# PixArt-like two-layer attention block on one core: queries and self keys projected two batches at a time, modulations with the conditioning stationary

## The chip, the cores and the metric

The kernel runs on one core of one Trainium2 chip. The metric is the device time of one execution in microseconds, as the median of the runs. TensorE's granted clock has two levels, 2.4 and 1.2 GHz, shown as 1.0 and 0.5.

## What is computed

Eight batches of 112 tokens with 256 channels go through a cross attention over 375 context tokens (layer 0), then through a self attention, a second cross attention over the same context, and an MLP with 1,024 hidden channels (layer 1). All attentions have 16 heads of 16 channels. A conditioning vector per batch gives scales, shifts and gates.

```python
xq  = ada_ln(x, silu(c) @ Wss_q);  xkv = ada_ln(ctx, silu(c) @ Wss_kv)
x   = x + (mha(xq @ Wq + bq, split(xkv @ Wkv + bkv)) @ Wp + bp)                 # attention 0..7
m   = silu(c) @ ada_w + ada_b        # shift, scale, gate for the self attention and for the MLP
h   = layer_norm(x) * (1 + scale_msa) + shift_msa
x   = x + gate_msa * (mha(h @ qkv_w + qkv_b) @ self_o_w + self_o_b)             # attention 8..15
h   = layer_norm(x, g, b)
x   = x + (mha(h @ q_w + q_b, split(ctx @ kv_w + kv_b)) @ cross_o_w + cross_o_b) # attention 16..23
h   = layer_norm(x) * (1 + scale_mlp) + shift_mlp
x   = x + gate_mlp * (gelu(h @ w1 + b1) @ w2 + b2)
```

## The kernel before

Every engine works through a list written out by hand in the source, in that order. A token is a letter, a number and sometimes a step: `F3.5@0` is the sixth piece of F for attention 3, into PSUM bank 0 of six. Attentions are numbered 0 to 7 (cross, layer 0), 8 to 15 (self), 16 to 23 (cross, layer 1); 24 to 31 stand for the MLP's inputs. Engines wait for each other only by semaphores, and each is strictly in order, so a token that waits holds up everything behind it on its engine.

One attention goes like this. L (VectorE, GpSimd) normalises the tokens, X (TensorE) transposes them and ScalarE applies the modulation into one of three `x_t` tiles. Q, and Z for the keys of a self attention, project them (four products of 112 columns in float32, each of which the chip executes as two instructions); ScalarE copies the result into one of two `job_full` tiles, GpSimd splits it into three bfloat16 parts in four steps (`split_job`), and SyncE writes the parts with six DMAs into the query stack (`load_job`; five slots of one batch) or into the self key stack (three slots). The context goes through s, R and n (statistics, root, normalisation), T (transposes), K (keys, split in the same way by ScalarE, VectorE and GpSimd, and written by six DMAs into one of four key stacks) and V (values).

Then F computes the scores once to find each row's maximum on VectorE (16 pieces for a cross attention, 4 for a self attention), C splits the maxima into three bfloat16 parts, N transposes them, and a DMA on ScalarE's queue (token m, `load_maxima`) writes them into the query stack as three more rows of the contraction. S computes the scores again, transposed and with the maxima subtracted, in units of four heads and 125 keys (12 units for a cross, 4 for a self attention); ScalarE exponentiates each unit into a ring of six `prob` tiles; P multiplies with the values, 24 instructions for three units, in four column groups side by side, 17 columns each. O copies the sums, 1, 2 and 3 (transpose, normalise, transpose, output projection, residual) close the attention. D and E are the MLP.

At the start H transposes the conditioning, G the biases; M0 and M1 compute the modulations of the context and of layer 0's queries, A0 those of layer 1, A1 its gates. M and A0 have the weights stationary (128 columns) and the conditioning moving (8 columns); VectorE adds the biases straight from PSUM. B multiplies the value biases through the output weights.

The order before starts like this on TensorE (its end of the first stage is `A0 N0 A1 K2 K2.1 S0`), and VectorE's starts `H0 s0 M0 n0`. The functions that matter are `modulation` (L451), `ada_modulation` (L464), `projection` (L533), `first_scores` (L556), `scores_t` (L584), `split_job` (L1137), `load_keys` (L1259) and `load_job` (L1270). Lines of the profile: L460, L473, L478 modulations; L542 projections; L553 self values; L566, L573 F; L601 S; L621 P; L658, L669 MLP; L805, L1142 to L1148 the split of a job; L1268, L1287 the copies.

## Time and profile before

| | |
|---|---|
| runs, us | 447.21, 447.20, 443.02; median 447.2 |
| the profiled execution | 444.01 us, of which the span from first to last instruction is 441.9 |
| mean granted clock | 0.992 |
| busy in the span | TensorE 94%, VectorE 59%, ScalarE 54%, GpSimd 51% |
| DMA | 48.86 MB in 67,264 packets, 31,639 of them under 512 B |

Busy times are sums of instruction durations in the span; an instruction of TensorE that waits after its weights are loaded counts as busy in part, since the ends of matmuls are modelled. The chain that ended last is followed back from the last instruction; its pieces give the pitch at which instructions of one kind follow each other.

### The profile page before, as it was taken

What the parts mean: (1) busy time and instruction counts of PE and PEld (TensorE: products, weight loads), DVE (VectorE), ACT (ScalarE), POOL (GpSimd) and SP (SyncE); (2) the same over time, 40 slices, a digit from 0 to 9 for tenths busy, and PEclk for the clock granted to TensorE, in tenths of its full rate; (3) what the DMA queues carried; (4) which work ended last, traced back from release to release, by engine and by line L of the source; (5) the groups of instructions that cost most, each with busy time, mean ns of one, the idle gap of its engine ahead of it and who ended that gap; (6) DMA issues with size and microseconds to landing.
All of it is one profiled execution on the core that took longest, in us unless ns stands there. A gap on an engine that the chain in (4) does not pass through costs nothing.

```text
span 441.9 us, 12460 instructions
## 1 busy us (share of the span) xinstructions
PE 416.8 (94%) x4449; PEld 315.8 (71%) x4449; DVE 261.9 (59%) x695; ACT 238.0 (54%) x542; POOL 225.5 (51%) x385
## 2 busy tenths in 40 slices
PE   3896999999999899999999999999999999999996
PEld 3684755688767777667777787667767777789984
DVE  4476669854876477983658413688899736211111
ACT  1264143578654664467666684557465667823320
POOL 7786961058865787264303487857711601483000
PEclk9999889999999999999999999999999999999999
DMA  8999998005789537816315164564630420300000
GB/s 232 188 218 262 228 198 202 5 18 134 158 207 214 122 77 153 186 42 163 77 37 108 49 132 109 138 146 80 140 78 5 98 44 4 85 13 10 22 21 21
DMA packets 67264, 48.86 MB, mean 111 GB/s; under 512 B 31639, under 2 KB 63905, under 8 KB 67193
## 3 DMA queue, kind: packets, MB, share of 16 engines
q1 hardware_dynamic: 65864, 47.78, 48.2%
q8 instruction: 37, 0.61, 0.6%
q10 hardware_dynamic: 1340, 0.29, 0.3%
q14 instruction: 23, 0.18, 0.2%
HBM read 17.27 MB, written 0.93 MB: 41 GB/s over the span
## 4 chain that ended last, share of the span: by engine, by line
PE 84%; DMA 6%; DVE 3%; issue 2%; POOL 2%; SPq 2%; ACT 1%; ACTq 0%; POOLq 0%; DVEq 0%
PE bank L601 12%; PE bank L621 11%; PE bank L566 10%; PE bank L510 8%; PE bank L521 8%; PE bank L669 6%; PE bank L542 6%; PE bank L658 6%; PE bank L647 5%; DMA q_stack<-nm_t 4%; PE bank L635 2%; PE bank L499 2%; PE bank L530 2%; PE bank L553 1%; DMA weights<-in_L_xcond_Wp_dram 1%
## 5 line engine op out<-in xcount | busy, mean ns | idle before, releaser
L735 ACT ACTIVATE prob<-bank 125x448 f32<-125x448 f32 (+1 forms) x224 | 112.6, 544 | 42.4 <-PE bank L601 40.9
L934 DVE TENSOR_REDUCE nmax<-bank 112x1 f32<-112x375 f32 x256 | 120.6, 538 | 21.7 <-PE bank L566 21.4
L566 PE MATMUL bank<-k_stack,q_stack 96*128 96x375 bf16 x256 | 61.0, 322 | 3.2 <-issue 1.1
L601 PE MATMUL bank<-q_stack,k_stack 99*128 99x112 bf16 x768 | 59.8, 213 | 4.3 <-DMA q_stack<-nm_t 3.8
L601 PEld LDWEIGHTS bank<-q_stack,k_stack 99*128 99x128 bf16 x768 | 44.3, 98 | 22.8 <-ACT prob L735 7.4
L621 PE MATMUL bank<-prob,v_tokens 125*17 125x112 f32 x1536 | 49.3, 261 | 0.1
L1127 POOL TENSOR_SCALAR x_norm<-x_tokens,x_mv,x_rstd 112x256 f32<-112x256 f32 x32 | 39.5, 1233 | 6.2 <-PE bank L530 2.9
L621 PEld LDWEIGHTS bank<-prob,v_tokens 125*17 125x17 f32 x1536 | 33.0, 97 | 12.2 <-issue 5.4
L1121 POOL TENSOR_SCALAR x_veps<-x_mv 112x1 f32<-112x1 f32 x32 | 7.4, 230 | 66.8 <-DVE x_mv L927 65.4
L773 ACT ACTIVATE k_parts<-bank,bias_channels 128x375 bf16<-128x375 f32 x32 | 18.4, 576 | 41.4 <-PE bank L510 41.4
L566 PEld LDWEIGHTS bank<-k_stack,q_stack 96*128 96x128 bf16 x256 | 22.7, 97 | 17.8 <-issue 11.1
L964 DVE SCALAR_TENSOR_TENSOR k_rest<-bank,bias_channels,k_parts 128x375 f32<-128x375 f32 x32 | 19.3, 605 | 24.8 <-ACT k_parts L773 24.6
L1133 POOL CAST k_parts<-k_rest 128x375 bf16<-128x375 f32 x32 | 15.9, 497 | 33.8 <-DVE k_rest L964 33.8
L669 PE MATMUL bank<-late_space,k_stack 128*112 128x256 f32 x128 | 28.5, 381 | 0.6 <-ACT k_stack L822 0.6
L1135 POOL TENSOR_TENSOR k_parts<-k_rest,k_parts 128x375 bf16<-128x375 f32 x32 | 27.3, 852 | 2.6
L1008 DVE TENSOR_TENSOR k_stack<-bank,k_stack 112x256 f32<-112x256 f32 x8 | 3.4, 425 | 41.9 <-PE bank L669 41.9
L1142 POOL CAST job_part<-job_full 128x224 bf16<-128x224 f32 x32 | 11.8, 370 | 30.7 <-DMA q_stack<-job_part 15.0
L822 ACT ACTIVATE k_stack<-bank,bias_channels 128x224 f32<-128x224 f32 x32 | 14.3, 447 | 23.8 <-PE bank L658 23.8
L669 PEld LDWEIGHTS bank<-late_space,k_stack 128*112 128x112 f32 x128 | 22.3, 177 | 6.0 <-issue 0.9
L805 ACT ACTIVATE job_full<-bank,bias_channels 128x112 f32<-128x112 f32 x64 | 19.2, 351 | 13.5 <-PE bank L542 12.3
L658 PE MATMUL bank<-weights,late_space 128*128 128x224 f32 x128 | 25.8, 354 | 0.0
L510 PE MATMUL bank<-ctx_t,weights 128*128 128x375 f32 x64 | 24.8, 531 | 0.9 <-ACT ctx_t L762 0.8
(128 smaller groups left out, 788.6 us busy)
## 6 DMA issues: line engine op xcount, KB each, us to landing
k_stack<-k_parts SPq DMA_DIRECT2D x96, 187.5 KB, 4.3
q_stack<-job_part SPq DMA_DIRECT2D x144, 56.0 KB, 2.5
ctx_tokens<-in_ctx_dram SPq DMA_DIRECT2D x16, 336.0 KB
k_self_stack<-job_part SPq DMA_DIRECT2D x48, 56.0 KB, 2.1
late_space<-in_L_xcond_mlp_w_dram SPq DMA_DIRECT2D x4, 512.0 KB, 6.1
late_space<-in_L_xcond_ada_w_dram SPq DMA_DIRECT2D x2, 768.0 KB, 6.1
gate_self<-gate_rows SPq DMA_DIRECT2D x8, 112.0 KB, 3.0
k_stack<-gate_rows SPq DMA_DIRECT2D x1, 896.0 KB, 5.3
```

Source lines behind the costliest of these rows:

```text
L510: last = pe.matmul(bank[:, 0:L], w[:, c, n * P:(n + 1) * P], sh.ct[CI[i] % 2][:, c, :], start=c == 0, stop=c == CH - 1)
L521: last = pe.matmul(bank[0:KT, (t % 2) * C:(t % 2 + 1) * C], sh.ct[CI[i] % 2][:, c, t * KT:(t + 1) * KT], sh.wkv[i // B][:, c, C:2 * C], st ...
L542: last = pe.matmul(bank[:, m * T:(m + 1) * T], sh.wq[i // B][:, c, at + m * P:at + (m + 1) * P], xt[:, c, :], start=c == 0, stop=c == CH - 1)
L566: last = pe.matmul(bank[:, 0:L], sh.q[0:DEEP, slot, k * T:k * T + P], sh.k_st[CI[i] % N_KST][0:DEEP, k, 0:L], start=True, stop=True)
L601: last = pe.matmul(sh.score_t[n % 2][:, j * T:(j + 1) * T], stored, sh.q[:, POS[i] % N_Q, h * T:(h + 1) * T], start=True, stop=True)
L621: last = pe.matmul(pv[32 * j:32 * j + D + 1, a * T:(a + 1) * T], v, sh.prob[(UNIT0[i] + u) % N_PROB][0:rows, j * T:(j + 1) * T], start=t = ...
L658: last = pe.matmul(bank[:, 0:2 * T], sh.w1[:, c, m * P:(m + 1) * P], sh.xtm[:, c, 2 * p * T:2 * (p + 1) * T], start=c == 0, stop=c == CH - 1)
L669: last = pe.matmul(bank[0:T, 0:C], sh.hid[p % 2][:, m, j * T:(j + 1) * T], sh.w2[:, m, :], start=m == 0, stop=m == NH - 1)
L735: act.activation(sh.prob[n % N_PROB][0:rows, :], sh.score_t[n % 2][0:rows, 0:GH * T], ACT.Exp, scale=SCALE).then_inc(sg.exp_done, 1)
L934: dve.tensor_reduce(nmax[:, k:k + 1], bank[0:T, 0:L], AX_X, ALU.max, negate=True).then_inc(free, 1)
L1127: pool.tensor_scalar(sh.xn[j][:, :], sh.x[:, b, :], sh.mv[:, j, 0:1], sh.rstd[:, j:j + 1], ALU.subtract, ALU.mult).then_inc(sg.xn_done, 1)
L1135: pool.tensor_tensor(kp[:, 2, n, :], sh.kr[:, n, :], kp[:, 1, n, :], ALU.subtract).then_inc(sg.split_done, 1)
```

## The change

Queries and self keys are projected for two neighbouring batches at once: `x_t`, `job_full`, `job_rest` and `job_part` hold 2 x 112 columns, a projection waits for both X and has 224 columns, and each of the six DMAs writes both batches' columns of the stack, side by side per head. There are 12 Q and 4 Z in place of 24 and 8. There is one `job_full`/`job_part` in place of two, two `x_t`, three query slots of a pair, two self key slots of a pair, three key stacks in place of four, and eight `prob` tiles in place of six.

M and A have the conditioning stationary (8 columns in each of four column groups, two for A1) and the weights moving (128 or 256 columns). Their results have the batches on partitions; VectorE copies them to SBUF (`rows_copied`), new tokens J0, J1 and J2 transpose them back on TensorE, and VectorE adds the biases then. The gates are 64 partitions of which two groups of eight are used, and are written to DRAM with two DMAs. Loaded biases, conditioning and copied rows lie in `prob` tiles, gates in the modulation weights' space. ScalarE issues the nine late bias rows after its read of H0. The lists of all engines are written anew; the diff shows parts of them.

```diff
--- before.py
+++ after.py
-N_KST, N_V, N_Q, N_SELF, N_PROB, N_XT, N_CTX, N_GATE, N_BANK = 4, 3, 5, 3, 6, 3, 3, 2, 6
-SEQ = [0, 1, 3, 2, 8, 4, 9, 10, 5, 11, 16, 6, 12, 7, 17, 14, 13, 18, 19, 15, 20, 21, 22, 23]
+N_KST, N_V, N_SV, N_PROB, N_CTX, N_GATE, N_BANK, N_Q, N_SELF, N_XT, N_JOB = 3, 3, 3, 8, 3, 2, 6, 3, 2, 2, 1
+SEQ = [0, 1, 3, 2, 9, 8, 4, 11, 5, 6, 10, 7, 12, 13, 17, 16, 15, 14, 18, 19, 21, 20, 22, 23]
...
-H0@0 G0@1 M0@2 G1@3 T0@4 T0.1@5 K0@1 K0.1@0 M1@2 V0@3 X0@4 T1@5 T1.1@1 X1@0 V0.1@2 Q0@3 Q1@4 K1@0 K1.1@5 X3@2 V1@1
-Q3@3 V1.1@4 T2@0 T2.1@2 X2@5 T3@1 T3.1@3 B0@4 Q2@0 F0@5 X4@2 F0.1@1 F0.2@4 F0.3@3 F0.4@0 F0.5@5 F0.6@1 F0.7@2 F0.8@4
-F0.9@3 F0.10@0 F0.11@5 F0.12@1 F0.13@2 F0.14@4 K3@3 K3.1@0 F0.15@5 V3@1 V3.1@2 A0@4 N0@3 A1@5 K2@0 K2.1@1 S0 S0.1 F1@2
...
+H0@0 G0@1 M0@2 J0@3 G1@4 T0@5 T0.1@0 K0@2 K0.1@1 M1@3 V0@4 J1@5 V0.1@0 X1@2 X0@3 T1@1 T1.1@5 Q0@4 K1@0 K1.1@2 V1@3
+V1.1@1 X3@5 X2@4 Q2@0 T3@2 T3.1@3 B0@1 T2@5 T2.1@4 V3@0 K3@2 F0@3 F0.1@5 F0.2@1 F0.3@4 F0.4@0 F0.5@3 F0.6@5 F0.7@1
+F0.8@4 F0.9@0 F0.10@3 K3.1@5 F0.11@1 F0.12@4 F0.13@0 F0.14@3 F0.15@1 A0@4 V3.1@0 A1@3 N0@1 J2@2 K2@0 S0 S0.1 F1@5
+F1.1@1 F1.2@4 F1.3@2 S0.2 S0.3 F1.4@5 S0.4 P0@1 S0.5 S0.6 F1.5@4 F1.6@2 F1.7@5 F1.8@0 S0.7 P0.1 S0.8 S0.9 F1.9@4
+F1.10@2 F1.11@5 F1.12@0 S0.10 P0.2 S0.11 F1.13@4 F1.14@2 P0.3 F1.15@5 K2.1@0 10@4 V2@1 20@2 V2.1@5 N1@4 30@1 T4@2
...
+F4.5@3 F4.6@4 F4.7@5 Q10@2 S9 S9.1 F4.8@1 F4.9@0 F4.10@3 F4.11@4 F4.12@5 F4.13@2 F4.14@1 S9.2 F4.15@0 S9.3 P9@3 N8@4
+P9.1 W10@5 19@2 Z10@1 29@3 N4@0 F5@4 F5.1@5 F5.2@2 F5.3@0 F5.4@1 S8 S8.1 F5.5@3 F5.6@4 F5.7@5 F5.8@2 S8.2 F5.9@0 S8.3
+P8@1 F5.10@3 P8.1 S4 S4.1 F5.11@4 F5.12@5 18@2 S4.2 F5.13@1 F5.14@0 S4.3 F5.15@3 39@4 28@2 P4@5 Q6@1 S4.4 S4.5 V6.1@2
+38@0 P4.1 S4.6 S4.7 F11@3 F11.1@4 F11.2@1 F11.3@2 S4.8 T17@0 S4.9 T17.1@3 P4.2 S4.10 S4.11 K17@4 P4.3 N11@1 K17.1@0
...
+N21@5 F20.2@1 F20.3@3 X23@2 F20.4@0 F20.5@5 F20.6@4 F20.7@1 F20.8@3 F20.9@2 Q22@0 S21 S21.1 F20.10@5 F20.11@4 F20.12@1
+F20.13@3 F20.14@2 F20.15@0 V20.1@5 S21.2 S21.3 T23@4 T23.1@1 V22@3 P21@5 K23@2 K23.1@0 N20@4 S21.4 S21.5 V22.1@1 218@3
+F22@2 F22.1@4 F22.2@0 S21.6 F22.3@1 F22.4@2 P21.1 S21.7 S21.8 F22.5@4 F22.6@3 F22.7@0 F22.8@1 S21.9 F22.9@2 F22.10@4
+P21.2 S21.10 S21.11 F22.11@3 F22.12@0 F22.13@1 F22.14@2 S20 F22.15@4 P21.3 S20.1 S20.2 V23@3 P20@0 N22@1 S20.3 S20.4
+V23.1@2 S20.5 119@4 318@3 S20.6 P20.1 S20.7 S20.8 F23@1 F23.1@2 F23.2@4 F23.3@5 S20.9 F23.4@3 F23.5@1 P20.2 S20.10
...
+def pair(i):
+
+    return i - i % 2
+
+XT_ORDER = list(dict.fromkeys(pair(p) for p in LN_ORDER if p < NA))
-JOBS = [(kind, p, 0) for p in XT_ORDER for kind in ("Q", "Z")[:1 if cross(p) else 2]]
+Q_ORDER = list(dict.fromkeys(pair(i) for i in SEQ))
+Q_AT = {i: k for k, i in enumerate(Q_ORDER)}
+JOBS = [(kind, p, 0) for p in sorted(XT_ORDER, key=lambda p: max(LN_AT[p], LN_AT[p + 1])) for kind in ("Q", "Z")[:1 if cross(p) else 2]]
...
+    sh.prob = [sb(f"prob{i}", [P, GH * T]) for i in range(N_PROB)]
...
-    sh.gates = sb("gates", [B, 2, C])
+
+    sh.gates = z[0:64, 0:C]
+    sh.mod_rows = [sh.prob[-3][:, 0:P], z[:, C:2 * C]]
-    sh.v_self = sb("v_self", [T, N_SELF, H, D + 1])
-    sh.prob = [sb(f"prob{i}", [P, GH * T]) for i in range(N_PROB)]
+    sh.v_self = sb("v_self", [T, N_SV, H, D + 1])
-    sh.rows, sh.rows_p = sb("bias_loaded", [N_ROWS, P]), sb("bias_ordered", [N_ROWS, P])
+    sh.rows, sh.rows_p = sh.prob[-1][0:N_ROWS, 0:P], sh.prob[-1][0:N_ROWS, P:2 * P]
-    sh.cond, sh.silu_t = sb("cond", [B, C]), sb("silu_t", [P, CH, B])
+    sh.cond, sh.silu_t = sh.prob[-2][0:B, 0:C], sb("silu_t", [P, CH, B])
-    sh.xt = [sb(f"x_t{i}", [P, CH, T]) for i in range(N_XT)]
-    sh.full = [sb(f"job_full{i}", [P, CH, T]) for i in range(2)]
-    sh.rest = sb("job_rest", [P, CH, T])
-    sh.part = [sb(f"job_part{i}", [P, 3, CH, T], BF16) for i in range(2)]
+    sh.xt = [sb(f"x_t{i}", [P, CH, 2 * T]) for i in range(N_XT)]
+    sh.full = [sb(f"job_full{i}", [P, CH, 2 * T]) for i in range(N_JOB)]
+    sh.rest = sb("job_rest", [P, CH, 2 * T])
+    sh.part = [sb(f"job_part{i}", [P, 3, CH, 2 * T], BF16) for i in range(N_JOB)]
...
-        for m in range(2):
-            for k in range(CH):
-                o = (m * CH + k) * B
-                for kk in range(CH):
-                    last = pe.matmul(bank[:, o:o + B], sh.wss[:, g, kk, m * C + k * P:m * C + (k + 1) * P], sh.silu_t[:, kk, :],
-                                     start=kk == 0, stop=kk == CH - 1)
+        for kk in range(CH):
+            for j in range(2 * CH):
+                last = pe.matmul(bank[32 * j:32 * j + B, 0:P], sh.silu_t[:, kk, :], sh.wss[:, g, kk, j * P:(j + 1) * P],
+                                 start=kk == 0, stop=kk == CH - 1)
...
-        if f[1] == 0:
-            for m in range(4):
-                for k in range(CH):
-                    o = (m * CH + k) * B
-                    for kk in range(CH):
-                        last = pe.matmul(bank[:, o:o + B], sh.wada[:, kk, ADA_PART[m] + k * P:ADA_PART[m] + (k + 1) * P],
-                                         sh.silu_t[:, kk, :], start=kk == 0, stop=kk == CH - 1)
-        else:
-            for g in range(2):
-                for kk in range(CH):
-                    last = pe.matmul(bank[0:B, g * C:(g + 1) * C], sh.silu_t[:, kk, :], sh.wada[:, kk, ADA_GATE[g]:ADA_GATE[g] + C],
+        for kk in range(CH):
+            if f[1] == 0:
+                for m in range(4):
+                    last = pe.matmul(bank[32 * m:32 * m + B, 0:C], sh.silu_t[:, kk, :], sh.wada[:, kk, ADA_PART[m]:ADA_PART[m] + C],
                                      start=kk == 0, stop=kk == CH - 1)
+            else:
+                for g in range(2):
+                    last = pe.matmul(bank[32 * g:32 * g + B, 0:C], sh.silu_t[:, kk, :], sh.wada[:, kk, ADA_GATE[g]:ADA_GATE[g] + C],
+                                     start=kk == 0, stop=kk == CH - 1)
+        last.then_inc(sg.filled, 1)
+
+    def modulation_transposed(f):
+        source = ("M", f[1], 0) if f[1] < 2 else ("A", 0, 0)
+        wait_read(pe, sg, source)
+        bank = take(f)
+        for k in range(1 if f[1] < 2 else CH):
+            last = pe.transpose(bank[:, k * P:(k + 1) * P], sh.mod_rows[f[1] // 2][:, k * P:(k + 1) * P], sh.ident[:, :])
...
-        wait_read(pe, sg, ("X", i, 0))
+        wait_read(pe, sg, ("X", i, 0), ("X", i + 1, 0))
-                last = pe.matmul(bank[:, m * T:(m + 1) * T], sh.wq[i // B][:, c, at + m * P:at + (m + 1) * P], xt[:, c, :],
+                last = pe.matmul(bank[:, 2 * m * T:2 * (m + 1) * T], sh.wq[i // B][:, c, at + m * P:at + (m + 1) * P], xt[:, c, :],
...
-        j = JOB_NO["Q", i, 0]
-        pe.wait_ge(sg.job_in[j % 2], 16 * NTERM * (j // 2 + 1))
-        slot = POS[i] % N_Q
+        j = JOB_NO["Q", pair(i), 0]
+        pe.wait_ge(sg.job_in[j % N_JOB], 16 * NTERM * (j // N_JOB + 1))
+        slot = Q_AT[pair(i)] % N_Q
-            bank = take(f)
-            last = pe.matmul(bank[:, 0:L], sh.q[0:DEEP, slot, k * T:k * T + P], sh.k_st[CI[i] % N_KST][0:DEEP, k, 0:L], start=True, stop=True)
+            bank, o = take(f), column(i, k)
+            last = pe.matmul(bank[:, 0:L], sh.q[0:DEEP, slot, o:o + P], sh.k_st[CI[i] % N_KST][0:DEEP, k, 0:L], start=True, stop=True)
...
-                    wait_read(act, sg, ("M", 0, 0))
+                    wait_read(act, sg, ("J", 0, 0))
...
-            if i < NA and XT_AT[i] >= N_XT:
-                o = XT_ORDER[XT_AT[i] - N_XT]
-                wait_filled(act, sg, ("Q", o, 0), *([] if cross(o) else [("Z", o, 0), ("W", o, 0)]))
+            if i < NA and XT_AT[pair(i)] >= N_XT:
+                o = XT_ORDER[XT_AT[pair(i)] - N_XT]
+                wait_filled(act, sg, ("Q", o, 0), *([] if cross(o) else [("Z", o, 0), ("W", o, 0), ("W", o + 1, 0)]))
-                wait_read(act, sg, (("M", 1, 0), ("A", 0, 0), ("G", 1, 0), ("A", 0, 0))[i // B])
+                wait_read(act, sg, (("J", 1, 0), ("J", 2, 0), ("G", 1, 0), ("J", 2, 0))[i // B])
...
-            if j >= 2:
-                act.wait_ge(sg.job_step, 4 * (job_split_no(JOBS[j - 2]) + 1))
+            if j >= N_JOB:
+                act.wait_ge(sg.job_step, 4 * (job_split_no(JOBS[j - N_JOB]) + 1))
-                last = act.activation(sh.full[j % 2][:, m, :], bank[:, m * T:(m + 1) * T], ACT.Identity, bias=sh.bias[:, 1, row:row + 1])
+                last = act.activation(sh.full[j % N_JOB][:, m, :], bank[:, 2 * m * T:2 * (m + 1) * T], ACT.Identity, bias=sh.bias[:, 1, row:row + 1])
...
-    load_rows(act, sh, sg.rows_late_in, ins, ROWS[2:])
...
+        if kind == "H":
+            load_rows(act, sh, sg.rows_late_in, ins, ROWS[2:])
...
+    def rows_copied(f):
+        wait_filled(dve, sg, f)
+        if f == ("M", 1, 0):
+            wait_filled(dve, sg, ("J", 0, 0))
+        elif f[0] == "A":
+            wait_filled(dve, sg, ("M", 0, 0), ("M", 1, 0))
+        rows = sh.mod_rows[f[0] == "A"]
+        dve.tensor_copy(rows, sh.bank[BANK[f]][:, 0:rows.shape[1]]).then_inc(sg.free[BANK[f]], 1)
...
+    def gates(f):
+        wait_filled(dve, sg, f, ("M", 0, 0), ("M", 1, 0))
+        dve.wait_ge(sg.bgate_in, 32)
+        dve.tensor_tensor(sh.gates, sh.bank[BANK[f]][0:64, 0:C], sh.bgate, ALU.add).then_inc(sg.free[BANK[f]], 1)
...
-        full, part = sh.full[j % 2], sh.part[j % 2]
+        full, part = sh.full[j % N_JOB], sh.part[j % N_JOB]
         wait_read(pool, sg, f)
-        wait(pool, sg.job_in[j % 2], 16 * NTERM * (j // 2))
+        wait(pool, sg.job_in[j % N_JOB], 16 * NTERM * (j // N_JOB))
...
-            wait_filled(sp, sg, ("M", 0, 0), ("M", 1, 0), ("A", 0, 0), ("A", 1, 0))
+            wait_filled(sp, sg, ("M", 0, 0), ("M", 1, 0), ("A", 0, 0), ("A", 1, 0), ("J", 2, 0))
+            sp.wait_ge(sg.gate_dram, 32)
...
-            dest, terms = sh.q[:, POS[i] % N_Q, :], TERMS_Q
-            if POS[i] >= N_Q:
-                o = SEQ[POS[i] - N_Q]
-                sp.wait_ge(sg.st_psum, UNIT0[o] + units(o))
+            dest, terms, at, order, ring = sh.q, TERMS_Q, Q_AT, Q_ORDER, N_Q
...
+        if at[i] >= ring:
+            o = order[at[i] - ring]
+            sp.wait_ge(sg.st_psum, max(UNIT0[x] + units(x) for x in (o, o + 1)))
-            sp.dma_start(dest[t:DEEP:NTERM, 0:H * T].rearrange("d (h x) -> d h x", h=HC),
-                         sh.part[j % 2][:, w, :, :]).then_inc(sg.job_in[j % 2], 16)
+            sp.dma_start(dest[t:DEEP:NTERM, at[i] % ring, 0:2 * H * T].rearrange("d (h x) -> d h x", h=HC),
+                         sh.part[j % N_JOB][:, w, :, :]).then_inc(sg.job_in[j % N_JOB], 16)
...
-            sp.dma_start(gate_rows, sh.gates[:, :, :]).then_inc(sg.gate_dram, 16)
+            for g in range(2):
+                sp.dma_start(gate_rows[:, g, :], sh.gates[32 * g:32 * g + B, :]).then_inc(sg.gate_dram, 16)
...
-H0 s0 M0 n0 L1 L0 K0 s1 K0.1 n1 M1 L3 s2 s3 L2 n2 K1 L4 K1.1 n3 s4 B0 F0 F0.1 F0.2 F0.3 F0.4 F0.5 F0.6 F0.7 F0.8 F0.9
...
+H0 M0 J0 s0 n0 L1 L0 K0 s1 M1 K0.1 J1 n1 L3 L2 s2 s3 K1 K1.1 n3 n2 s4 B0 F0 F0.1 F0.2 F0.3 F0.4 F0.5 F0.6 F0.7 F0.8
...
+t0 R0 t1 r0 L1 L0 w0 K0 R1 K0.1 L3 L2 Q0 R3 R2 t2 K1 Q2 R4 K1.1 b3 b0 w1 t4 t3 o0 b2 K3 b1 K3.1 R5 K2 R6 K2.1 L8 K4
+K4.1 R7 L9 L4 K5 K5.1 L5 Q8 w2 b8 K6 b5 b9 b4 Z8 L11 K6.1 L6 Q4 b6 L7 b7 L10 K7 K7.1 Q10 Z10 Q6 b11 b10 K17 K17.1 L12
+L17 b17 b12 L13 L16 b16 Q12 L14 K16 Z12 L18 K16.1 b13 b18 Q16 K18 L19 K18.1 b19 L15 Q14 K19 Z14 K19.1 L20 K21 b20 Q18
+K21.1 b15 b14 L25 L24 L21 b21 Q20 L22 b22 K20 K20.1 K22 K22.1 L23 b23 Q22 K23 K23.1 L26 L27 L29 L28 L30 b28 b25 L31
...
+l0 c0 l2 h0 l3 l19 l1 c1 o1 o2 h3 l4 l20 c3 c2 l5 l10 l12 K0 l21 l7 c4 l22 Q0 l13 c5 c6 l14 Q2 K1 l6 l8 o3 K3 l9 l11
+G0 K2 g9 g8 c7 l15 K4 c17 l16 K5 c16 Q8 l17 Z8 K6 c18 Q4 l18 Q10 Z10 g11 g10 c19 Q6 K7 g12 K17 Q12 c21 g13 c20 Z12 K16
+Q16 c22 K18 Q14 c23 Z14 g15 g14 Q18 K19 K21 Q20 K20 K22 Q22 K23 m0 y1 y0 y2 y3 y5 y4 y7 y6
```

## Rows read from the trace of the kernel before

**Rows 1.** Page, part 1: busy us, share of the span, instructions of each engine

```profile
PE 416.8 (94%) x4449; PEld 315.8 (71%) x4449; DVE 261.9 (59%) x695; ACT 238.0 (54%) x542; POOL 225.5 (51%) x385
```

**Rows 2.** Windows: stretch; length, busy us (instructions) per engine, PEclk, DMA share, GB/s

```profile
12.30:39.70 27.40, 23.59 (x124) 18.47 (x125) 14.92 (x50) 14.07 (x32) 20.37 (x34) 1.00 1.01 218
39.70:61.30 21.60, 20.51 (x87) 12.74 (x88) 14.32 (x41) 3.48 (x7) 18.24 (x30) 0.84 0.96 219
61.30:381.80 320.50, 312.75 (x3926) 232.10 (x3925) 217.80 (x565) 200.54 (x459) 162.46 (x274) 1.00 0.48 105
```

**Rows 3.** Chain that ended last, pieces: start us, length us, what (instructions)

```profile
7.30 3.60 PE bank L460 x16
...
30.15 6.40 DMA weights<-in_L_xcond_Wp_dram
...
37.71 0.88 PE bank L542 x8
...
50.37 4.29 PE bank L473 x32
...
54.88 3.51 PE bank L478 x8
...
58.40 3.35 PE bank L510 x8
...
64.23 0.70 PE bank L621 x24
...
73.75 4.07 DMA q_stack<-nm_t
...
134.50 1.73 PE bank L521 x8
...
137.74 7.04 DMA q_stack<-nm_t
...
168.15 2.59 PE bank L510 x8
...
278.81 0.70 issue
...
398.59 6.07 PE bank L658 x32
```

**Rows 4.** Windows of 1 us within the A stage, columns as in rows 2

```profile
51.00:52.00 1.00, 1.00 (x11) 1.00 (x11) 0.23 (x1) 0.00 (x0) 0.85 (x3) 1.00 1.14 193
...
54.00:55.00 1.00, 1.00 (x6) 0.79 (x6) 0.30 (x4) 0.00 (x0) 1.00 (x2) 0.50 0.72 151
```

**Rows 5.** Timeline, front: start, us, engine, line, operation [idle before, releaser]

```profile
4.56 0.32 ACTq L856 DMA_DIRECT2D bias_loaded<-in_L_xcond_mlp_b_dram  x1
...
19.24 1.84 PE L460 MATMUL bank<-silu_t,late_space 128*128 128x8 f32 x16
...
40.07 6.91 DVE L934 TENSOR_REDUCE nmax<-bank 112x1 f32<-112x375 f32 x15
...
55.27 0.88 ACTq L842 DMA_DIRECT2D q_stack<-nm_t  x1
...
81.01 0.41 PEld L601 LDWEIGHTS bank<-q_stack,k_stack 99*128 99x128 bf16 x8 [0.18 <-issue]
```

**Rows 6.** Groups of GpSimd by form: busy us, mean ns; idle before, releasers

```profile
L1135 POOL TENSOR_TENSOR k_parts<-k_rest,k_parts 128x375 bf16<-128x375 f32 x32 | 27.3, 852 | 2.6
...
L1144 POOL TENSOR_TENSOR job_rest<-job_full,job_part 128x224 f32<-128x224 f32 x32 | 19.6, 613 | 2.6
...
L1142 POOL CAST job_part<-job_full 128x224 bf16<-128x224 f32 x32 | 11.8, 370 | 30.7 <-DMA q_stack<-job_part 15.0 <-ACT job_full L805 14.1 <-DMA k_self_stack<-job_part 1.0
```

**Rows 7.** Group of ScalarE that reads 224 columns, columns as in rows 6

```profile
L822 ACT ACTIVATE k_stack<-bank,bias_channels 128x224 f32<-128x224 f32 x32 | 14.3, 447 | 23.8 <-PE bank L658 23.8
```

**Rows 8.** Timeline of SyncE's queue and GpSimd around one query copy, from 270 us

```profile
270.40 3.77 SPq L1287 DMA_DIRECT2D q_stack<-job_part  x6
...
275.69 0.37 POOL L1142 CAST job_part<-job_full 128x224 bf16<-128x224 f32 x1 [1.42 <-DMA q_stack<-job_part]
```

More of the change, by code:

```diff
@@ L265, in place, with column @@
     return h % HC * CH + h // HC
+def column(i, h):
+    return (2 * h + i % 2) * T
 def wait(eng, sem, count):
@@ L397, in signals @@
     sg.k_in = [sems.new(f"k_in{s}") for s in range(N_KST)]
-    sg.job_in = [sems.new(f"job_in{s}") for s in range(2)]
+    sg.job_in = [sems.new(f"job_in{s}") for s in range(N_JOB)]
     sg.nm_in = [sems.new(f"nm_in{s}") for s in range(2)]
@@ L870, in silu @@
         dve.memset(sh.warm[:, :], 0.0).then_inc(sg.free[BANK[f]], 1)
-    def modulation(f, out, first, source, row):
-        bank = sh.bank[BANK[f]]
-        for m in range(len(out)):
-            o = (first + m) * CH * B
-            bias = source[:, row[m]:row[m] + CH].rearrange("p (k o) -> p k o", o=1).broadcast_to([P, CH, B])
-            last = dve.scalar_tensor_tensor(sh.mod[:, out[m], :, :], bank[:, o:o + CH * B].rearrange("p (k b) -> p k b", b=B), MODS[out[m]], bias,
+    def rows_copied(f):
[6 more added lines that the diff above has]
+        dve.tensor_copy(rows, sh.bank[BANK[f]][:, 0:rows.shape[1]]).then_inc(sg.free[BANK[f]], 1)
```

278 lines of the change are left out of this document (133 added, 145 removed).

## Prediction

> **What bounds the kernel now.** I read the page's busy shares first [rows 1]: TensorE is busy for 416.8 of 441.9 us (94%). The kernel is bound by TensorE, so the first question on each edit is how much TensorE time it removes, and the second whether something else waits there anyway. The windows by stretch [rows 2] say where TensorE is not full: from 12.3 to 39.7 us it is busy 23.59 of 27.4 us with the DMA engines at a share of 1.01, so the front is set by loads and by chains between engines. From 61.3 to 381.8 us, the steady part, it is busy 312.75 of 320.5 us. That includes short matmuls that wait for a bank or an exponential, so I also price the written order by the back-to-back pitch of each kind of token in the chain that ended last [rows 3]: 0.70 us for the 24 instructions of a value group, 1.73 for eight products 256 columns wide, 2.59 for a batch's keys, 0.9 for a projection, and so on. By that sum some 297 us of work lie between S0 and D0, so roughly 24 us of the steady part are handshakes and waits. The longest kind is the copy of a batch's row maxima, which its S units wait for: 4.07 us in one piece of the chain and 7.04 in another, where key copies were in flight.
>
> **Projections (Q, Z).** Before there are 24 Q and 8 Z, each eight instructions with 112 columns, 0.88 us [rows 3], up to 0.96 in other pieces of the same chain; I take 0.90, in sum 28.8 us. After there are 12 + 4, each eight instructions with 224 columns. The nearest row is the MLP's 128x224 product, 32 instructions in 6.07 us [rows 3], so 1.52 for eight and 24.3 in all. **4.5 us less**. If the wide ones cost twice the narrow ones it would be 0; the MLP row excludes that, since weight loads of the same 128x128 shape stand in it.
>
> **Modulations (M, A).** Before: 3.60 us for M0, 1.84 for M1, 4.29 for A0 and 3.51 for A1 [rows 3, 5], 13.2 in sum. After, the conditioning (8 columns) is the stationary side and four column groups stand side by side. The nearest row is the value group, also four column groups: 24 instructions with 112 columns in 0.70 us. Scaled by count and columns, each M takes 16/24 x 128/112 x 0.70 = 0.53, A0 16/24 x 256/112 x 0.70 = 1.07, A1 (two groups) about 1.0. The new transposes J are four instructions, 0.5 us by the 128-wide transposes of the same chain. Sum 3.6 us, **9.6 less**. Were the groups to run one after another, each at the 0.216 us of a 256-column product, A0 would take 3.5 and A1 1.7, and the saving would be some 6.
>
> The Trainium skill (TensorEngine Tiling (Array Packing), Key Properties) speaks against this: a change of the tiling mode drains TensorE. The row that bears on it is the weight load of L601 just after a value group, with 0.18 us idle ahead of it [rows 5]; four new stretches with a change at either end would be 8 x 0.18 = 1.4 us. By the rule with that row the saving is 8.2, without it 9.6.
>
> **Clock.** In the A stage the granted clock is 1.00 from 51 to 52 us and 0.50, the 1.2 GHz level, from 54 to 55 us [rows 4], while TensorE was busy all the time with products of eight columns. A1 and the start of K2 ran at it: K2's eight products took 3.35 us where 2.59 is usual [rows 3]. That is 0.7 us more if the clock stays up. In sum 4.5 + 9.6 + 0.7, **about 14 to 15 us of TensorE time go away**.
>
> **What of it reaches the end.** Front first. M0's result now goes through a copy on VectorE, the transpose J0 and only then the modulation's reads, and on VectorE the first context's statistics (s0), which ran under M0, have moved behind all three. I count M0 as 1.0 at the half clock, copy 0.3, J0 0.4, reads 0.3, then s0 1.4, GpSimd's root 1.2 and the normalisation 1.2: 5.8 us in a row, where M0, reads and normalisation took 5.0 from 7.30 [rows 3] to the start of T0 at 12.3. The nine late bias rows, which ScalarE now issues behind its read of H0 at 0.32 us each [rows 5], stand 2.9 us in front of G0's read, and J0's read waits for G0; silu in turn no longer waits for G0. T0 starts 0 to 1.5 us later. M1 gets 1.3 us shorter, but a little later B0 waits for a weight whose DMA issues at 30.15 us and lands 6.40 later [rows 3], behind the same issues in SyncE's list as before. So **M brings nothing: 0 to -1.5; I take B0 one later**.
>
> A0, A1 and K2 are different: they lie between the first batch's F and S0, which follows K2 at 61.7 us [rows 3]. After them another chain is the bound. B0 at 36.6 + 1, then T2, V3 and K3 (about 4 us at the prices above) put F0 at 42; its sixteen maxima run at VectorE's pace, 6.91 us for 15 [rows 5], so to 49.4; K3's rest and the split C0 end near 51; N0 and its copy take 0.5; then comes the DMA of the maxima, 0.88 to issue [rows 5] and 4.07 to 7.04 in all [rows 3]. S0 can start between 55.5 and 58.5. Between N0 and S0 the new order holds only J2 and half of K2 (some 1.6 us), so TensorE waits there. I take **S0 at 57.1, 4.6 earlier**; of the 9 us of A, K2's clock and J2, the other half turns into that wait.
>
> Behind S0: the order before has 20 Q and 8 Z left (25.2 us), the new one 10 and 4 (21.3): 3.9 less. X4 and K2.1, which stood in front, now come behind: 1.5 more. **2.4 less.**
>
> **What the pairs, the one job buffer and the three key stacks add.** After its projection a pair goes through two reads on ScalarE at 0.447 (the 224-column row) [rows 7]; four steps on GpSimd, which are 0.370 and 0.613 for 224 elements, while a subtraction of 375 takes 0.852 [rows 6], so a 448-element subtraction is about 0.97 and a cast at most 0.74, 3.4 in sum against 2.0 now; six issues on SyncE in 3.77; and the last landing 1.4 after that (issues end at 274.17, GpSimd's wait for them at 275.6) [rows 8]. In sum 9.5 us, where a single batch took at most 8.1. From Q22's end to F22 the new order holds V20.1, T23, V22, K23, V22.1, P21, six S, six F and small tokens, 10.1 us: 0.6 to spare. The least cover before was 11 (Q23 to F23). With a single buffer Z is queued behind all of Q: GpSimd's split of Z waits until Q's last copy has landed, and norms and key splits stand behind it there, the next keys behind it on SyncE. From Q10's end to F11 that is 0.9 + 3.4 + 3.8 + 1.4 + 3.4 + 3.8 + 1.4 = 18.1 against 18.7 of work in between; 13 and 15 have 1.0 and 1.5 more, 8 has 3.4. Three stacks: K23's copies may be issued only after S21's last unit; 8.8 us of work lie between it and F23 against 3.8 + 1.4, or 3.8 + 4.1 by the maxima's row. So all of these fit, but with little slack, and the chain before already shows 0.70 us of waiting ahead of F13 [rows 3], whose keys Z13 had just landed. I put **1 us more of waits**, with bounds -2 (192 copy issues become 96 and 32 splits 16, so SyncE, GpSimd and ScalarE are emptier, and two more probability tiles let the exponentials run ahead) and +20 (rival 3).
>
> **Sum** on the profiled execution's 444.0 us (span 441.9 and 2.1 around it): -4.6 at S0, -2.4 behind it, +1 of waits: **438.0**. That execution lies between the runs shown, 443.0 and 447.2, and 3.2 below their median; by the median the same 6.0 gives 441.2. I forecast the middle, **439.5**.
>
> **Rivals.**
> 1. *The wait at S0 doesn't form.* If the maxima's copy lands like the job copies (0.88 and 1.4), S0 starts at 53 and is 4 earlier still, and emptier queues make the waits -2 in place of +1: 7 lower, 432.5. Against: DMA is at a share of 0.96 from 39.7 to 61.3 us [rows 2].
> 2. *The tight chains take it back.* Four self pairs and the three last cross pairs late by about 1 us each, a little more than F13 was: 6 more than the sum has, 445.5, no change. For: slacks of 0.6. Against: the waits partly replace one another.
> 3. *Slower: the single job buffer decides.* If job copies land behind key copies after the 4.07 of the maxima's row and not 1.4, a Q-Z chain is 5.3 longer, a single one 2.7. Taken off their slack that is some 4 on each of four self pairs and 2 on four cross pairs, 24 us; where waits overlap less, 15 to 20 stay: about 456. The kernel gets slower than now when these waits pass 7 us in sum. For: slack of about 1. Against: DMA's share in the steady part is 0.48 [rows 2], half the front's.
> 4. *The change doesn't do what it says:* the groups don't run side by side. A takes 5.2 in place of 2.1, N0 and S0 come 2 later: 441.5. Against: the value group's pitch, 29 ns per instruction.
>
> **Chances.** Forecast 0.45, rival 1 0.17, rival 2 0.19, rival 3 0.14, rival 4 0.05. The range 428 to 452 holds the forecast and rivals 1, 2 and 4 but for their tails, and leaves rival 3 out. The forecast's own range is 434 to 444 (S0 between 55.5 and 58.5, waits from -2 to +3, the base 444.0 or 447.2). One per cent of the median is 4.5 us, about what a measurement of this kernel can tell from no change: faster is below 442.7. Forecast 0.41 of 0.45, rival 1 all, rival 4 0.04: 0.62. Slower, above 451.7, is rival 3 and a tail of rival 2: 0.16. The rest is 0.22.
>
> **What the profile after would show.** Sixteen projections of 1.5 us; A0 near 1 us and no stretch at the 0.50 clock after it; a wait of TensorE for the maxima's DMA just ahead of S0, which starts at 55.5 to 58.5 us; no wait over 1.5 us ahead of F11, F13, F15, F22 or F23. I am wrong if S0 starts later than 59 us, or if waits for job or key copies of more than 5 us in sum stand in front of F.

## The result: slower by 1.9%

The changed kernel takes 453.3 us (median of four runs, 452.1 to 454.7) beside 445.1 for the kernel before on the same chip (442.4 to 447.2): ratio 1.019, 95% interval 1.011 to 1.027. The forecast was 439.5 and the range ended at 452. Ratios here and below are of executions in the faster of the two states that a kernel's executions fall into, so they aren't the quotients of the medians beside them, which are over all. The profiled execution has a span of 450.7 us, 8.8 longer than before, and it breaks up at three starts on TensorE:

| on TensorE, us | before | reckoned | after |
|---|---|---|---|
| first product of F0 | 39.7 | 42 | 42.6 |
| N0 | 54.6 | about 51 | 57.4 |
| S0 | 61.6 | 57.1 | 64.3 |
| S0 to D0 | 320.1 | 318.7 | 326.9 |
| D0 to the end | 60.2 | 60.2 | 59.5 |

So 7.2 us were lost against the reckoning ahead of S0 and 8.2 between S0 and D0. The page's busy shares, which answer to [rows 1], show the saving that was meant, 5.6 us of TensorE, and a longer span around it:

```profile
PE 411.2 (91%) x4309; PEld 305.4 (68%) x4309; DVE 265.4 (59%) x699; ACT 230.9 (51%) x510; POOL 214.9 (48%) x320
```

Pieces of the chain that ended last, in the columns of [rows 3], show what stands in the path now: a load of `ada_w`, the copy of the maxima, and then, from 120 to 175 us, a string of job copies and GpSimd's splits; in that stretch of the chain before, the longest piece was a copy of maxima, and no copy of a job stood in it.

```profile
6.08 1.01 PE bank L477 x16
...
40.23 12.45 DMA late_space<-in_L_xcond_ada_w_dram
...
52.77 1.27 PE bank L488 x16
...
56.05 1.39 PE bank L492 x8
...
57.87 6.39 DMA q_stack<-nm_t
...
123.83 5.38 DMA q_stack<-job_part
129.32 0.57 POOL job_part L1179
...
145.24 5.59 DMA q_stack<-job_part
...
153.16 1.60 PE bank L564 x8
...
162.31 3.49 DMA q_stack<-job_part
...
173.23 2.35 DMA k_self_stack<-job_part
```

**Ahead of S0.** In the timeline of TensorE (columns as in [rows 5]) A0 waits for the second half of its weights, N0 comes only behind A1, and S0 waits for the copy of the maxima:

```profile
52.77 1.27 PE L488 MATMUL bank<-late_space,silu_t 128*8 128x256 f32 x16 [2.39 <-DMA late_space<-in_L_xcond_ada_w_dram]
53.98 2.07 PE L543 MATMUL bank<-weights,ctx_t 128*125 128x256 f32 x4
55.98 1.46 PE L492 MATMUL bank<-late_space,silu_t 128*8 128x256 f32 x8
57.37 0.23 PE L603 MATMUL bank<-ident_bf,nparts 112*48 112x112 bf16 x1
...
64.31 0.93 PE L623 MATMUL bank<-q_stack,k_stack 99*128 99x112 bf16 x8 [4.38 <-DMA q_stack<-nm_t]
...
135.10 0.41 PE L552 MATMUL bank<-ident,x_norm 112*128 112x112 f32 x2 [2.78 <-POOL x_norm L1164]
```

**Behind S0.** The last row is a wait of 2.78 us for a normalisation. GpSimd's timeline has the reason: the normalisation is queued behind a split, and the split waited until the one job buffer had landed in the query stack. Such waits of GpSimd aren't new, [rows 6] have 16.0 us of them and this profile 23.0; new is that one of them holds up TensorE.

```profile
129.32 0.56 POOL L1179 CAST job_part<-job_full 128x448 bf16<-128x448 f32 x1 [3.46 <-DMA q_stack<-job_part]
...
133.81 1.24 POOL L1164 TENSOR_SCALAR x_norm<-x_tokens,x_mv,x_rstd 112x256 f32<-112x256 f32 x1
...
165.92 0.56 POOL L1179 CAST job_part<-job_full 128x448 bf16<-128x448 f32 x1 [6.87 <-DMA q_stack<-job_part]
...
175.69 0.56 POOL L1179 CAST job_part<-job_full 128x448 bf16<-128x448 f32 x1 [6.36 <-DMA k_self_stack<-job_part]
```

**The clock.** Windows of TensorE alone (length, busy us with instructions, granted clock, DMA share, GB/s) show, from the third row on, what follows each of the two waits: the clock is at 0.50, the 1.2 GHz level, while TensorE is busy all the time.

```profile
48.00:50.00 2.00, 2.00 (x6) 0.50 0.68 186
...
54.00:56.00 2.00, 2.00 (x9) 0.50 1.14 185
...
62.00:64.00 2.00, 0.00 (x0) 0.93 1.14 196
64.00:66.00 2.00, 1.69 (x12) 0.50 1.14 182
66.00:68.00 2.00, 2.00 (x18) 0.50 0.97 215
68.00:70.00 2.00, 2.00 (x34) 0.50 0.20 49
...
134.00:136.00 2.00, 0.90 (x4) 0.84 0.63 175
136.00:138.00 2.00, 2.00 (x8) 0.50 0.63 177
...
64.30:391.30 327.00, 315.15 (x3842) 0.99 0.47 101
```

The last row closes the account of the steady part: it is idle for 327.00 - 315.15 = 11.9 us where [rows 2] have 7.8, so 4.1 more; and it is busy for 2.8 us more than from S0 to D0 before, though about 2.4 us less work stands there. Most of the difference is time at the half clock, about 4.8 us by the windows.

The first two rows are a low clock ahead of S0: V3.1 and A1 took 2.07 and 1.46 us there, where e5 (below), with the same list on TensorE, has 1.13 and 1.04 at the full clock.

The theories for the runs were: **A**, the single job buffer; **B**, the place of N0 and the traffic ahead of the maxima's copy; **C**, the clock behind a wait; and, against all three, that the column groups or the pairs cost more than they save.

### The profile page after: what moved, and what is told of

Read it like the earlier page. It is cut to its first block, busy times and chain, and to the rows that moved or that the text cites. A ratio compares the mean times of both kernels' runs of the same rounds, so it can differ in the third digit from the quotient of the medians.

```text
span 450.7 us, 11944 instructions
## 1 busy us (share of the span) xinstructions
PE 411.2 (91%) x4309; PEld 305.4 (68%) x4309; DVE 265.4 (59%) x699; ACT 230.9 (51%) x510; POOL 214.9 (48%) x320
## 4 chain that ended last, share of the span: by engine, by line
PE 69%; DMA 12%; POOL 7%; DVE 3%; SPq 3%; issue 3%; ACT 1%; ACTq 0%; POOLq 0%; DVEq 0%
PE bank L644 10%; PE bank L623 10%; PE bank L543 7%; PE bank L532 7%; PE bank L588 6%; PE bank L692 6%; PE bank L681 5%; DMA q_stack<-nm_t 4%; PE bank L670 4%; DMA q_stack<-job_part 3%; PE bank L564 3%; SPq L1324 3%; DMA late_space<-in_L_xcond_ada_w_dram 3%; PE bank L521 2%; PE bank L658 2%
## 5 line engine op out<-in xcount | busy, mean ns | idle before, releaser
L588 PE MATMUL bank<-k_stack,q_stack 96*128 96x375 bf16 x256 | 62.5, 330 | 5.2 <-issue 1.3
L623 PEld LDWEIGHTS bank<-q_stack,k_stack 99*128 99x128 bf16 x768 | 45.7, 99 | 25.5 <-DMA q_stack<-nm_t 7.0
L798 ACT ACTIVATE k_parts<-bank,bias_channels 128x375 bf16<-128x375 f32 x32 | 18.4, 576 | 40.7 <-PE bank L532 34.5
L1179 POOL CAST job_part<-job_full 128x448 bf16<-128x448 f32 x16 | 8.9, 558 | 41.9 <-ACT job_full L830 18.8
L692 PEld LDWEIGHTS bank<-late_space,k_stack 128*112 128x112 f32 x128 | 22.3, 177 | 6.3 <-issue 1.3
L543 PE MATMUL bank<-weights,ctx_t 128*125 128x256 f32 x96 | 25.6, 407 | 0.0
```

What stands on the lines that cost most here:

```text
L543: last = pe.matmul(bank[0:KT, (t % 2) * C:(t % 2 + 1) * C], sh.ct[CI[i] % 2][:, c, t * KT:(t + 1) * KT], sh.wkv[i // B][:, c, C:2 * C], st ...
L588: last = pe.matmul(bank[:, 0:L], sh.q[0:DEEP, slot, o:o + P], sh.k_st[CI[i] % N_KST][0:DEEP, k, 0:L], start=True, stop=True)
L623: last = pe.matmul(sh.score_t[n % 2][:, j * T:(j + 1) * T], stored, sh.q[:, Q_AT[pair(i)] % N_Q, column(i, h):column(i, h) + T], start=Tru ...
L692: last = pe.matmul(bank[0:T, 0:C], sh.hid[p % 2][:, m, j * T:(j + 1) * T], sh.w2[:, m, :], start=m == 0, stop=m == NH - 1)
```

## The experiments

Each kernel was timed beside runs of the kernel before on one chip. The medians of before were 445.6 (first four), 445.8 (next four), 445.9 (next three) and 444.0 (the last), so ratios are what to compare. The changed kernel itself has 1.019.

| run | median, us | ratio to before, interval |
|---|---|---|
| e1 two job buffers | 448.5 | 1.008 (1.004 to 1.012) |
| e2 N0 ahead of A0 | 448.2 | 1.009 (1.005 to 1.013) |
| e3 wait filled | 449.2 | 1.011 (1.006 to 1.015) |
| e4 old order, groups in A | 440.6 | 0.989 (0.984 to 0.993) |
| e5 loads later | 456.1 | 1.019 (1.014 to 1.025) |
| e6 = e1 + e2 | 447.3 | 1.003 (0.999 to 1.007) |
| e7 = e6 + loads later | 455.4 | 1.020 (1.015 to 1.025) |
| e8 = e7 + K3.1 behind F0 | 454.0 | 1.016 (1.011 to 1.021) |
| e9 = e6 + weights behind K3 | 444.3 | 0.994 (0.990 to 0.997) |
| e10 = e9 + loads spread | 443.5 | 0.997 (0.992 to 1.002) |
| e11 = e10, one buffer | 446.7 | 1.004 (1.000 to 1.007) |
| e12 = e10, l17 moved | 441.9 | 0.994 (0.990 to 0.998) |

### One cause at a time

**e1, two job buffers.** The constants and, to make room, the remainder in place:

```diff
-N_KST, ..., N_JOB = 3, 3, 3, 8, 3, 2, 6, 3, 2, 2, 1
+N_KST, ..., N_JOB = 3, 3, 3, 8, 3, 2, 6, 3, 2, 2, 2
-        pool.tensor_tensor(sh.rest[:, :, :], full[:, :, :], part[:, 0, :, :], ALU.subtract)...
+        pool.tensor_tensor(full[:, :, :], full[:, :, :], part[:, 0, :, :], ALU.subtract)...
```

> The changed kernel with two job buffers in place of one (the room comes from taking job_rest away: the remainder is made in job_full itself); every order stays. Theory A (the single buffer decides, rival 3 at a smaller size): GpSimd's waits for landed job copies (3.8 us at 42.7, 3.5 at 129.3, 6.9 at 165.9, 6.4 at 175.7) go, with them TensorE's 2.8 us at 132.3, the 4 us at the 0.50 clock behind it and about 2 us ahead of F4 and F11: the stretch from S0 to D0, 327.0 us, gets 5 to 7 shorter, the kernel 446 to 448 against 453.3 for the changed one. Theory B (the front alone made it slower): the stretch gets 1 us shorter or none, 452 to 453.

Measured: 448.5, ratio 1.008 where the changed kernel has 1.019, some 4.6 us less. Theory A stands, a little under what it promised, and B alone can't explain the result. In its profile, an execution of 452.4 us, the wait at the normalisation is gone and S0 to D0 takes 324.0 us, 3 less where theory A had 5 to 7. A second buffer doesn't end the waits: 2.0 us remain ahead of F4, as in e6.

**e2, N0 ahead of A0.**

```diff
-... F0.15@1 A0@4 V3.1@0 A1@3 N0@1 J2@2 K2@0 S0 ...
+... F0.15@1 V3.1@0 N0@1 A0@4 A1@3 J2@2 K2@0 S0 ...
```

> The changed kernel with V3.1 and N0 ahead of A0 and A1 on TensorE; the other engines' orders stay. Theory B (N0 stands behind A0, which waits until 52.7 us for the second half of ada_w): N0 at 54.4 in place of 57.4, S0 at 60.8 to 61.5 in place of 64.3, 3 to 3.5 us faster plus what the clock gives, about 449 to 450. Rival: the copy of the maxima lands behind K3's key copies, which are issued from 56.8 us on, or behind the weights, whenever it is issued: S0 stays at 63 or later, 452 to 453.

Measured: 448.2, 4.5 us less by the ratios. F0 to S0 took 18.4 us where the changed kernel took 21.7, which looks like theory B. But in e3 and e5, which leave N0 behind A1, the same stretch took 18.1 and 17.9 us in their profiles (22.3 in e1), so it varies by as much without this edit. And the chain of waits of this run has `56.52 6.43 DMA q_stack<-nm_t`: the copy of the maxima is as late after its issue as before, and S0 waits for it again, 1.15 us. The rival is right in that half. S0 to D0 took 321.8 us at a mean clock of 1.00, and there TensorE was busy for 310.7 us. Set against 315.15 in the changed kernel, that is the price of the half clock, 4.5 us; set against 312.4 in the kernel before ([rows 2], without the 0.3 us of K2 that they begin with), it is the net saving there. Of the 6.5 us between the spans of the two profiled executions 5.1 lie behind S0, where the edit changes no order. So the gain in the total is measured, and that it comes from the place of N0 is not shown. The window, in the columns of the clock windows above:

```profile
63.00:384.80 321.80, 310.67 (x3842) 1.00 0.48 104
```

**e3, the wait filled.** K2's first product group is made four times, which changes no result:

```diff
-        for c in range(CH):
+        for c in list(range(CH)) * (4 if f == ("K", 2, 0) else 1):
```

> The changed kernel with K2's first group of products made four times instead of once just ahead of S0 (the same result each time, some 3.9 us of work in the 4.4 us in which TensorE waits for the maxima). Theory C (the low clock behind S0 follows from that wait): the clock stays at 1.00 behind S0, the 6.3 us at 0.50 from 64 to 70.3 us go, and the end comes about 3 us earlier, 450. Rival (the clock falls for what came before, the wait from 50.4 to 52.8 and the eight-column products): no gain, 453 to 454.

Measured: 449.2, about 3.7 us less with more work in the kernel. Its windows behind S0 (at 63.6 us) stay at the full clock, which answers to the 0.50 above:

```profile
64.00:66.00 2.00, 1.90 (x25) 1.00 1.11 174
66.00:68.00 2.00, 2.00 (x42) 1.00 1.14 174
68.00:70.00 2.00, 2.00 (x42) 1.00 1.15 194
...
128.00:130.00 2.00, 0.12 (x3) 1.00 0.00 0
130.00:132.00 2.00, 0.92 (x4) 0.59 0.64 176
132.00:134.00 2.00, 2.00 (x8) 0.50 0.63 176
```

Theory C stands. The rival's wait at A0 was missing in this execution too, but e6 rules the rival out: there A0 doesn't wait for its weights, S0 waits 4.1 us, and the clock is low from 64 to 71 us; the eight-column products stand in both. What TensorE lacked ahead of S0 was work, and the low clock behind it was the wait's second price. The other wait of 3 us, at 128 to 131 us, wasn't filled, and the 0.50 follows it as in the changed kernel. In this execution F0 began 2.9 us later than in the changed kernel and A0 didn't wait for `ada_w`, which had landed: that wait comes and goes (2.4 us in the changed kernel's profile, 2.9 in e1's, 1.1 in e5's, none here). So part of the gain may be chance, and the interval overlaps that of the changed kernel.

**e4, the old order with column groups in A only.** In the kernel before, A0, A1 and the new J2 as the change makes them, projections one batch at a time, everything else as it was:

```diff
-... V3@1 V3.1@2 A0@4 N0@3 A1@5 K2@0 K2.1@1 S0 ...
+... V3@1 V3.1@2 A0@4 N0@3 A1@5 J2@2 K2@0 K2.1@1 S0 ...
```

> The kernel before, its own orders and its single-batch projections, with only A0 and A1 done in column groups and the transposes J2 between A1 and K2. By the prediction's step: 8.0 us of A become 2.7, N0 comes 3 us earlier, S0 at about 57 in place of 61.7, 4.6 us faster than before: 440.5. Rival: A0 now waits for ada_w (issued at 42.5) or N0 for its copy, S0 at 60 to 61 and the granted clock falls in the wait: 0 to 1.5 us faster, 444 to 445.

Measured: 440.6, ratio 0.989, 5.0 us faster than before. Its timeline of TensorE:

```profile
51.30 1.05 PE L472 MATMUL bank<-late_space,silu_t 128*8 128x256 f32 x16
52.28 0.23 PE L587 MATMUL bank<-ident_bf,nparts 112*48 112x112 bf16 x1
52.45 1.04 PE L476 MATMUL bank<-late_space,silu_t 128*8 128x256 f32 x8
53.41 0.44 PE L485 MATMUL bank<-ident,late_space 128*128 128x128 f32 x2
53.69 2.69 PE L516 MATMUL bank<-ctx_t,weights 128*128 128x375 f32 x8
56.22 0.56 PE L607 MATMUL bank<-q_stack,k_stack 99*128 99x112 bf16 x8
```

A0 and A1 take 1.05 and 1.04 us, N0 stands between them, K2 runs at the full clock (2.69, where [rows 3] have 3.35), and S0 starts at 56.2. S0 to D0 took 323.1 us in this execution, 3 more than before, with the clock low for some 3.5 us behind each of two waits for maxima (1.3 and 1.9 us). So the column groups in A are worth about what was reckoned, in an order where N0 doesn't stand behind them and the key copies ahead of the maxima were issued early.

### The traffic in the middle

**e5, four loads behind Z10**, and e7, the same on top of e6:

```diff
-... c17 l16 K5 c16 Q8 l17 Z8 K6 c18 Q4 l18 Q10 Z10 g11 g10 c19 Q6 ...
+... c17 K5 c16 Q8 Z8 K6 Q4 c18 Q10 Z10 g11 g10 c19 l16 l17 l18 Q6 ...
```

> The changed kernel, one job buffer as it is, with four loads moved in SyncE's list: the MLP weights (l16, l17, l18) and the context c18 from between K4 and Q10 to behind Z10. Theory A1 (the single buffer hurts because the last landing takes 5.4 us at 123.8 and 5.6 at 145.2, behind these loads): landings of about 2.5, GpSimd's split of Z8 3 us earlier, no wait of TensorE at 132 us and none at F4, so S0 to D0 in 321 to 323 us in place of 326.9 and the kernel at 448 to 449. Theory A2 (the copies of keys ahead of the jobs set the landing, or the chain is too long with any landing): under 1 us, 452 to 453.

Measured: 456.1, no better than the changed kernel. In its profile Q8's last copy still lands 4.8 us after the start of the last issue (5.4 in the changed kernel) and the wait at the normalisation is still 2.2 us, so theory A1 fails; and the loads, issued together at 171.5, have made a new wait and a new stretch at the low clock:

```profile
182.19 0.93 PE L623 MATMUL bank<-q_stack,k_self_stack 99*128 99x112 bf16 x8 [3.83 <-DMA q_stack<-nm_t]
184.51 1.12 PE L588 MATMUL bank<-k_stack,q_stack 96*128 96x375 bf16 x3 [1.39 <-DMA q_stack<-job_part]
```

**e6, N0 first and two buffers.**

> The changed kernel with V3.1 and N0 ahead of A0 and with two job buffers. If the two causes are separate, their gains add: 4.9 and 5.1 from 453.3 give 443.3, 2 us faster than the kernel before. If they share one cause (each wait is followed by a stretch at the 0.50 clock and either edit removes the same one), 447 to 448 as with one of them.

Measured: 447.3, ratio 1.003. By the ratios 7 of the 9 us that the two edits gave singly: mostly separate causes with a shared rest, as far as intervals of 2 us to either side can tell. In its profile S0 still waits 4.1 us for the maxima, 7.8 behind N0, and F4 waits for a pair although a buffer is free:

```profile
138.23 3.77 SPq L1323 DMA_DIRECT2D q_stack<-job_part  x6
...
147.41 0.97 PE L587 MATMUL bank<-k_stack,q_stack 96*128 96x375 bf16 x5 [2.02 <-DMA q_stack<-job_part]
```

The issues end at 142.0, and F4 starts 5.4 us later. The prediction had put 1.4 for this from [rows 8].

**e7, both and the loads.**

> As the run with V3.1 and N0 first and two job buffers, and the four loads behind Z10. In the two-buffer kernel F4 still waited 2.0 us for Q4's copies (last landing 5.9 us after the last issue) and the clock was at 0.50 for some 4 us behind it. If the loads cause the late landing: 2 to 4 us less than without the move, 440 to 441. If K6's key copies, issued just ahead, cause it: no change, 443.

Measured: 455.4, ratio 1.020. The wait at F4 was 0.6 us and no low clock followed it, but at 178 us TensorE waited 5.3 us for maxima and then had the 0.50 clock until nearly 192. Moving a load from one chain puts it into another.

**e8, K3.1 behind F0.**

```diff
-... F0.10@3 K3.1@5 F0.11@1 F0.12@4 F0.13@0 F0.14@3 F0.15@1 V3.1@0 N0@1 ...
+... F0.10@3 F0.11@1 F0.12@4 F0.13@0 F0.14@3 F0.15@1 K3.1@5 V3.1@0 N0@1 ...
```

> As the run before it, with the second half of K3's keys behind the last score products of the first batch (F0.11 to F0.15) in place of ahead of them. Theory: the maxima stand idle 1.3 us while K3.1 runs at the 0.50 clock, so C0 and N0 come 1.5 us earlier and S0 with them: 439 to 440. Rival: the copy of the maxima lands behind the key copies in any case: no change, or 1 us slower where K3's second split now starts later.

Measured: 454.0. It is built on e7 and has e7's wait at 178 us; against e7 it is 0.4% faster with overlapping intervals. F0 to S0 fell from 18.6 to 16.7 us in the profiles. Inconclusive for the total.

### Both ends freed

**e9, the weights behind K3.**

```diff
-... Q2 K1 l6 l8 o3 K3 l9 l11 G0 K2 ...
+... Q2 K1 K3 l6 l8 o3 l9 l11 G0 K2 ...
```

> The changed kernel with V3.1 and N0 ahead of A0, two job buffers, and in SyncE's list the two weights and the ones of the self keys (l6, l8, o3) behind K3's copies, as the old order has them. With N0 first and two buffers alone N0 was at 55.4 us and S0 7.8 later; in the old order with the groups in A it was 3.9 later. Theory (the copy of the maxima, issued at 56.0, lands behind those 0.5 MB of weights issued from 54.6 on): N0 to S0 in 4.5 to 5.5 us, S0 at 60 to 61, less of the 0.50 clock behind it, 443 to 445. Rival (it lands behind K1's key copies, whose issues lasted until 54.6): N0 to S0 stays at 7 or more, 447.

Measured: 444.3, ratio 0.994: 4.2 us less than e6 by the ratios, faster than before for the first time with pairs in it. The place was only half right. N0 to S0 took 6.7 us, near the rival, not 4.5 to 5.5; F1 then waited 2.4 us more, and SyncE needed 13.5 us for the twelve issues of K1 and K3. Which of the copies ahead holds the maxima stays open.

**e10, e11 and e12: the MLP weights spread, then one buffer again, then one load moved out of a pair's way.**

```diff
 e10, e11
+... Q8 Z8 K6 Q4 Q10 Z10 c18 g11 g10 c19 Q6 K7 g12 K17 l16 Q12 c21 g13 c20 Z12 K16 l17 Q16 c22 K18 l18 Q14 ...
 e12
+... Q8 Z8 K6 Q4 Q10 Z10 c18 g11 g10 c19 Q6 K7 g12 K17 l16 l17 Q12 c21 g13 c20 Z12 K16 Q16 c22 K18 l18 Q14 ...
```

> As the run before it, and the three MLP weights each behind a key copy between 200 and 270 us (K17, K16, K18), where the DMA engines stand nearly idle, the context c18 behind Z10. With all of them at 174 us they made a copy of maxima 5.3 us late there, while the wait at F4 fell from 2.0 to 1.4 or less. Theory: no stretch at the 0.50 clock between 130 and 160 us and none at 180: 2 to 4 us less than without the spread, 440 to 442. Rival (another wait of the same size forms in the middle): no change.

Measured: 443.5, no different from e9 (0.997 and 0.994, intervals overlapping). The waits from 130 to 160 us are gone and S0 to D0 takes 320.9 us, but a wait of the same size has formed where l17 now stood ahead of a pair. So the rival holds for the total, and the theory for the place:

```profile
230.00:232.00 2.00, 1.40 (x9) 1.00 1.02 189
232.00:234.00 2.00, 0.00 (x0) 0.92 1.03 240
234.00:236.00 2.00, 1.23 (x5) 0.50 1.15 151
236.00:238.00 2.00, 2.00 (x14) 0.50 1.13 205
```

> As the run before it with a single job buffer again. Theory A2 (the buffer itself: the split of the next job waits for the last landing of the one before, with the loads out of the way too): waits at 132 us and ahead of F4 or F11 come back, 3 to 5 us slower than with two buffers. Theory A1 (only the loads made the landings late): the same time as with two buffers.

Measured: 446.7, 3.2 us more than e10, beside the same runs of the kernel before. The intervals just touch. In its profile, an execution of 452.3 us, TensorE waits 2.0 us at the normalisation again, at 132 us. That is theory A2: the single buffer costs by itself, with these loads out of the way too.

> As the run with N0 first, two buffers, the weights behind K3 and the MLP weights spread, but with l17 no longer between K16's key copies and the pair Q16 in SyncE's list: it stands beside l16 behind K17, at about 190 us, where the DMA engines are nearly idle until 204. In that run TensorE waited 3.4 us at 231.4 for the pair's copies and then had the 0.50 clock from 234 to 241. Theory: that stall is the load's, it goes, S0 to D0 becomes 315 to 317 us in place of 320.9, the kernel 438 to 440, faster than the kernel before by 1.2 to 1.6%. Rival: the pair Q16 is late by its own chain (projection, split, six issues, landing), and the wait stays at 2 us or more: 442 to 444, as without the edit.

Measured: 441.9 beside 444.0, ratio 0.994 (0.990 to 0.998). The wait at 231 us doesn't stand in its profile, while e11's, with l17 where e10 has it, has 2.7 us of it; so that was the load's. The total gained less than reckoned. Its profile, the longest of its twelve executions (447.4 us), has 3.3 us of waiting ahead of F1 and the low clock behind that; whether the others have it isn't known. It and e9 are faster than both kernels, and e4, without pairs, has the lowest ratio (0.989).

## Why the prediction was wrong

**The prices held.** A wide projection takes 1.51 to 1.60 us (reckoned 1.52). A0 and A1 take 1.05 and 1.04 us at the full clock, in e4 (1.07 and 1.0), M0 1.01 (1.0). With the clock up, TensorE's work from S0 to D0 is 310.7 us in e2 against 312.4 before: 1.7 less, reckoned 2.4. F0 was put at 42 and came at 42.6. Rival 4 is out: the groups run side by side. The drain that the Trainium skill (TensorEngine Tiling (Array Packing), Key Properties) puts on a change of mode isn't to be seen as a price here: in e4 A0's start to K2's start is 53.69 - 51.30 = 2.39 us, where the prediction's estimates without any drain, with N0's 0.17 from the same rows (52.28 to 52.45), make 1.07 + 0.17 + 1.0 + 0.25 = 2.49.

**The step that failed first** is "S0 at 57.1, 4.6 earlier". The wait for the maxima's copy formed as forecast, but N0, put at about 51, came at 57.4, and S0 followed 6.9 us behind it, at the end of the copy, where 6.1 had been reckoned. Of N0's 6.4 us, 2.8 lie ahead of the end of the split C0, at 53.8 in place of 51 (F0 began 0.6 later, and its last products stood behind K3.1 at the half clock). The other 3.5 lie behind it, where the prediction put nothing: in the new list A0, V3.1 and A1 stand ahead of N0, A0 waited 2.4 us for its weights, and V3.1 and A1 then ran largely at the half clock.

The wait was not one that a longer order had covered. TensorE was at A0 by 50.4 us, before at 50.2; but the second half of `ada_w`, issued at 40.2, took 12.45 us, where the two halves had taken 5.6 and 6.7 before. Why it landed later stays open. N0 behind A1 cost much where the weights came that late: it stood 14.8 us after F0 in the changed kernel and 15.3 in e1, but 11.3 and 10.6 in e3 and e5 with the same place, and 11.3 in e2 with N0 first. What stays in all of these is the copy: 6.9 to 7.4 us from N0 to S0. The rows of e5 on TensorE, F0, A0, N0 and S0:

```profile
42.38 3.64 PE L588 MATMUL bank<-k_stack,q_stack 96*128 96x375 bf16 x11
...
49.96 1.05 PE L488 MATMUL bank<-late_space,silu_t 128*8 128x256 f32 x16 [1.09 <-DMA late_space<-in_L_xcond_ada_w_dram]
...
52.97 0.23 PE L603 MATMUL bank<-ident_bf,nparts 112*48 112x112 bf16 x1
...
60.32 0.93 PE L623 MATMUL bank<-q_stack,k_stack 99*128 99x112 bf16 x8 [4.79 <-DMA q_stack<-nm_t]
```

With the same A in the old order it was 3.9, and S0 was at 56.2. So the price of A held, and the start of N0 and the landing of its copy did not.

**The second** is the term "1 us more of waits". Idle time between S0 and D0 grew by 4.1. The row behind it, 1.4 us from the end of the issues to landing, was a quiet one; counted in that way the four landings in the chain of the changed kernel took 4.8, 5.0, 1.8 and 1.7 us (the pieces above count from the start of the last issue). Rival 3 had named this mechanism and the single buffer, and they took their part. But its size was some four times too large or more (24 us, or 15 to 20; e1 and e11 give 3 to 5), so that its 456 lies near the 453.3 measured by luck in the main: S0 and the clock made up the rest. Part of the size is a misreading: it set 4.07 us, which count from the start of an issue of 0.88, against 1.4, which count from the end of the issues. Its place was another too: the longest wait, 2.8 us, stood at a normalisation behind GpSimd's split, and ahead of F there were two waits for job copies, of 0.5 and 0.9. "No wait over 1.5 us ahead of F11" held, and the kernel was late all the same. Rival 2's mechanism, tight chains, is what e6 still shows with two buffers, 2.0 us ahead of F4.

**The third wasn't in the sum.** The clock had only a gain, 0.7 us for not falling behind A. It fell instead, after A0 too (0.50 from 54 to 56 us), where the prediction had named the absence of that as a sign. Behind S0 4.4 us of waiting were followed by 0.50 until 70 us, 2.8 at 132 by 0.50 until 139, together about 4.8 us. The Trainium skill (TensorE: Matmul & The Clock Gate, HAM oscillation — how this bites in real kernels) says just this, that a wait for a DMA between stretches of work lets the engine drop to its low clock, so that what follows starts slowly. The windows of the changed kernel agree, and e3 shows it by filling the wait, but e2 has a wait of 3.1 us with no fall behind it. By the rows at S0 a wait that the sum puts at 4 us should have been put at 7.

In sum, 436.0 was reckoned for the span and 450.7 measured: 7.2 at S0; 8.2 in the steady part, of which 3.1 are idle time beyond the 1 allowed, 4.4 to 4.8 the clock (by the busy time of e2, by the windows) and the rest the saving that came out smaller; less 0.7 at the end.

**Left open.** The three key stacks weren't tried alone, since the old order issues keys further ahead than three stacks can hold. SyncE waits for a stack seven times, 16.5 us in sum, and no run here shows F late for that. M in column groups wasn't tried alone either, and neither were the pairs. That they pay in the total isn't shown: the best kernels with them have 0.994, e4 without them 0.989, with overlapping intervals.

## What to carry to other kernels

When a step is made shorter and the lists are rewritten, look at what now stands in front of the next chain and when its operands land: a short step with a late operand can hold up more than the long step did. So put the chain's head (here N0 and its copy) first and the short step into its wait. Price a copy's landing by rows where the queue is full, and count which engine's in-order list a shared buffer blocks, not only its consumer. And reckon with the clock behind each forecast wait of TensorE: in these profiles most waits of 2 us or more were followed by the low clock, and half the time spent there, 1.7 to 3.4 us behind a single wait, comes on top.

## What the hardware showed that was not expected

The clock behind a wait isn't the same each time. In e2, TensorE waited 3.1 us at the same normalisation and kept its clock, where 2.8 us in the changed kernel and 3.0 in e3 were followed by 0.50. In e4 waits of 1.3 and 1.9 us for maxima were followed by it, in the kernel before waits of 1.0 to 1.4 were not. The windows of e2:

```profile
126.00:128.00 2.00, 1.50 (x11) 1.00 0.00 0
128.00:130.00 2.00, 0.00 (x0) 1.00 0.19 54
130.00:132.00 2.00, 1.45 (x10) 1.00 0.62 175
```

So two executions of one kernel may differ by the 2 us or so that such a stretch costs; no run here shows that apart from other differences. And a SyncE issue isn't of fixed length: six key copies take 3.9 us to issue at 115 us in the changed kernel, and the six of K1 took 8.5 in e6, from 46 us on, with the DMA share at 1.09 in that window.
